# First loads in smaller pieces, in the order of their use and over two queues, with 20 warm-up matmuls

## The chip, the cores and the metric

The kernel runs on all 8 NeuronCores of one Trainium2 chip, the same program on each, and no core exchanges data with another. The metric is the device time in microseconds of the slowest core. Each core has TensorE (PE) for matmuls, VectorE (DVE), ScalarE (ACT), GpSimd (POOL), and SyncE (SP), which here only asks for transfers; 16 DMA engines per core carry the transfers between HBM and the core's memory.

## What is computed

Two blocks of cross attention and feed-forward on x (2 x 512 x 1024) with a context of 2 x 1024 x 1024, all residual:

```python
x = x + L0_xattn(layernorm(x), ctx)     # matmul of two fake-quantised operands
x = x + L0_ffn(layernorm(x))            # base weight + 8 LoRA experts, best 2 by a router
x = x + L1_xattn(layernorm(x), ctx)     # 32 query heads, 8 key/value heads of 128, rmsnorm on q and k, softmax
x = x + L1_ffn(layernorm(x))            # z = x A^T, gated by a router over 64 experts (16 taken), then B
```

The keys and values of the attention come from the context alone: `v = ctx @ v_proj_w.T`, `k = ctx @ k_proj_w.T`. So a core can begin with them before x has passed the first two steps, and the kernel does.

## The kernel before

Each core takes 128 query rows and the whole context of its batch entry. Matmuls run on pairs of f16 numbers: each f32 operand is split into a high part (ScalarE, a copy to f16, weights scaled by 64) and a low part (VectorE, operand minus high part), and a product is three matmuls per chunk of 128 contraction rows, `PASSES` high x high, high x low, low x high (L49).

The work of TensorE is a list of units (`UNITS`, L52). A unit is one product of a 128-row tile with a 1024 x 512 weight block: 8 chunks x 3 passes = 24 matmuls of 128x128 on 128x512. First come the units V: value block 0 for context tiles t = 0 to 7, then block 1; later K and Q. Three PSUM banks turn over (`UNIT_BANKS`, L59), so unit u waits until VectorE has read unit u-3 (`unit_used`, L1015).

A weight block is loaded in `PIECES` = 4 chunks (L33) of 128 x 1024 f32, 512 KB, into a ring of five stage buffers (`RING_W`); a context tile is 128 x 1024 f32, 512 KB, in a ring of three (`RING_T`). SyncE asks for all transfers, in one order written out by hand (L387 to L419): the start, then context tile 2 and weight chunks 2 and 3, small constants, x, then in turn the transposed context tiles 3 to 7 (`load_ctx_t`), the untransposed tiles (`load_ctx`) and weight chunks (`load_w`). It stands still wherever the buffer of a ring isn't free: tile t waits until tile t-3 has been split by VectorE (L379).

The start (`STARTS` = 2) covers tiles 0 and 1 and weight chunks 0 and 1, each in two halves of 128 x 512 f32 (256 KB): SyncE asks for tile 0a, chunk 0a, tile 0b, chunk 0b, tile 1a, chunk 1a, tile 1b, chunk 1b (L387 to L393). ScalarE (L551 to L559) and VectorE (L794 to L808) split them in that order. Behind this, ScalarE and VectorE handle, each in a fixed order, tile 2, chunks 2 and 3, tiles 3 and 4, then unit after unit: read unit u from PSUM (L488 on ScalarE, L698 on VectorE), then `between(u)` with the split of tile u+5 (L454, L632) and the rounding of an untransposed tile.

TensorE first runs `warm` (L986): `WARM_UP` = 9 matmuls on ones, which nothing reads. Then the first three units go chunk pair by chunk pair: (chunks 0, 1) of unit 0, of unit 1, (chunks 2, 3) of unit 0, of unit 1, then chunks 0 to 3 of unit 2, then chunks 4, 5 of all three, then 6, 7 (L1166 to L1169); each such step is 6 matmuls. Weight piece c holds chunks 2c and 2c+1. All later units run whole.

## Time and profile before

| what | us |
|---|---|
| median of 3 timed runs | 465.06 |
| lowest and highest of them | 438.26, 486.94 |
| span of the profiled execution, slowest core | 436.3 |
| spans of all cores in it | 432.9 to 436.3 |
| TensorE busy in that span | 417.1 |
| VectorE busy | 356.3 |
| ScalarE busy | 272.9 |

The profile is one execution, read on core 2, the slowest. Times of rows are microseconds from the first instruction of the core. L1023 is a line of the kernel above; a matmul record overlaps the one before it, so that 24 matmuls whose records are 379 ns long take 5.34 us together. The granted clock is the share of TensorE's full clock that the chip let through.

### The profile page before, as it was taken

Reading aid. Unit: us, or ns where it says so; the run is one execution under the profiler, and the core shown is the slowest. Engines: PE = TensorE matmul, PEld = TensorE weight load, DVE = VectorE, ACT = ScalarE, POOL = GpSimd, SP = SyncE. Lnnn points to the kernel's source line nnn. Section 1 sums busy time; section 2 is a strip of 40 time slices with the busy share of each in tenths; the row PEclk is TensorE's granted clock in tenths of the full one; section 3 lists DMA queues with packets and bytes.
Section 4 is the critical chain, followed back from the end, with each engine's and each line's share of the span. In section 5 each row is a group of like instructions: output and inputs, shape, how many; then the busy total and the mean of one; then the engine's idle time right before and its main releaser. Section 6 shows DMA issues by size and latency. Waiting matters only on the chain.

```text
span 436.3 us, 6071 instructions; the slowest of 8 cores (432.9 to 436.3 us)
## 1 busy us (share of the span) xinstructions
PE 417.1 (96%) x2163; PEld 216.9 (50%) x2164; DVE 356.3 (82%) x771; ACT 272.9 (63%) x533; POOL 7.8 (2%) x13
## 2 busy tenths in 40 slices
PE   4996999999999999999999999999999999999886
PEld 1442444454455445555554555554555555557363
DVE  2668799952599979799986989999998999888962
ACT  3428783402356644666637859888988888797610
POOL 1000000000000000000000000000000000000410
PEclk8899999999999999999999999999999999999969
DMA  7998587642187755487760342436453433345501
GB/s 162 329 284 284 178 259 202 137 144 55 47 189 194 186 159 142 112 189 177 189 159 2 98 96 80 113 98 153 127 154 98 124 118 96 109 127 153 145 2 48
DMA packets 18206, 62.36 MB, mean 143 GB/s; under 512 B 2304, under 2 KB 2432, under 8 KB 18176
## 3 DMA queue, kind: packets, MB, share of 16 engines
q1 hardware_dynamic: 18176, 61.98, 53.2%
q8 instruction: 17, 0.28, 0.3%
q14 instruction: 13, 0.11, 0.1%
HBM read 61.45 MB, written 0.52 MB: 142 GB/s over the span
## 4 chain that ended last, share of the span: by engine, by line
PE 80%; DVE 9%; DMA 7%; issue 1%; ACT 1%; SPq 0%; DVEq 0%; ACTq 0%
PE psum L1023 40%; PE psum L982 14%; PE psum L1100 9%; PE psum L1129 7%; PE psum L1115 6%; DMA v_mem<-in_ctx_t 5%; PE psum L1034 2%; DMA stage<-in_wblk 2%; PE psum L1142 1%; DVE w_mem L627 1%; DVE h L927 1%; DVE c_mem L900 1%; DVE c_mem L632 1%; DVE w_mem L834 1%; PE psum L1054 1%
## 5 line engine op out<-in xcount | busy, mean ns | idle before, releaser
L1023 PE MATMUL psum<-w_mem,c_mem 128*128 128x512 f16 x768 | 172.6, 383 | 9.1 <-DVE w_mem L807 4.9
L1023 PEld LDWEIGHTS psum<-w_mem,c_mem 128*128 128x128 f16 x768 | 75.2, 98 | 99.7 <-issue 7.5
L627 DVE SCALAR_TENSOR_TENSOR w_mem<-stage,w_mem 128x1024 f16<-128x1024 f32 x86 | 102.6, 1218 | 3.1 <-ACT w_mem L450 2.5
L450 ACT ACTIVATE w_mem<-stage 128x1024 f16<-128x1024 f32 x86 | 88.7, 1068 | 8.7 <-DMA stage<-in_wblk 8.7
L497 ACT ACTIVATE junk<-psum 128x128 bf16<-128x128 f32 x96 | 25.3, 281 | 50.1 <-PE psum L1023 50.1
L591 ACT ACTIVATE c_mem<-psum 128x512 f16<-128x512 f32 x64 | 34.7, 596 | 21.4 <-PE psum L1115 21.3
L1100 PE MATMUL psum<-k_mem,q_mem 128*128 128x512 f16 x192 | 46.7, 379 | 0.4 <-DVE stat L834 0.3
L834 DVE CUSTOM_DVE_ANT_0 w_mem<-psum,maskt 128x1024 f32<-128x1024 f32 x32 | 39.0, 1219 | 8.0 <-PE psum L1100 4.5
L982 PE MATMUL psum<-w_mem,h_mem 128*128 128x512 f16 x192 | 43.9, 379 | 1.5 <-DVE h_mem L852 0.7
L1023 PE MATMUL psum<-w_mem,ht 128*128 128x512 f16 x192 | 42.9, 379 | 0.0
L900 DVE TENSOR_TENSOR c_mem<-psum,c_mem 128x512 f16<-128x512 f32 x64 | 41.0, 682 | 1.0 <-ACT c_mem L591 0.9
L536 ACT ACTIVATE w_mem<-w_mem,stat 128x1024 f32<-128x1024 f32 x32 | 36.9, 1154 | 3.7 <-DVE stat L834 3.7
L1129 PE MATMUL psum<-c_mem,v_mem 128*128 128x512 f16 x168 | 38.5, 379 | 0.0
L1115 PE MATMUL psum<-ident,w_mem 128*128 128x128 f32 x256 | 33.2, 273 | 0.0
L1115 PEld LDWEIGHTS psum<-ident,w_mem 128*128 128x128 f32 x256 | 30.0, 140 | 6.2
L488 ACT ACTIVATE v_mem<-psum 128x512 f16<-128x512 f32 x16 | 9.4, 589 | 32.8 <-PE psum L1023 32.8
L1100 PEld LDWEIGHTS psum<-k_mem,q_mem 128*128 128x128 f16 x192 | 18.6, 98 | 21.7 <-DVE stat L834 0.6
L1023 PEld LDWEIGHTS psum<-w_mem,ht 128*128 128x128 f16 x192 | 18.8, 98 | 21.1
L982 PEld LDWEIGHTS psum<-w_mem,h_mem 128*128 128x128 f16 x192 | 18.6, 98 | 21.4 <-issue 2.4
L549 ACT ACTIVATE w_mem<-w_mem,stat 128x1024 f32<-128x1024 f32 x25 | 28.7, 1149 | 0.0
L698 DVE SCALAR_TENSOR_TENSOR v_mem<-psum,v_mem 128x512 f16<-128x512 f32 x16 | 11.0, 686 | 18.3 <-ACT v_mem L488 18.3
L1129 PEld LDWEIGHTS psum<-c_mem,v_mem 128*128 128x128 f16 x168 | 16.4, 98 | 16.7
(156 smaller groups left out, 390.6 us busy)
## 6 DMA issues: line engine op xcount, KB each, us to landing
stage<-in_wblk SPq DMA_DIRECT2D x94, 512.0 KB, 5.1
k_mem<-in_ctx_kn SPq DMA_DIRECT2D x8, 512.0 KB, 5.8
v_mem<-in_ctx_t SPq DMA_DIRECT2D x6, 512.0 KB, 11.9
v_mem<-in_ctx_t SPq DMA_DIRECT2D x4, 256.0 KB, 7.7
stage<-in_wblk SPq DMA_DIRECT2D x4, 256.0 KB, 8.1
stage<-in_wra SPq DMA_DIRECT2D x1, 544.0 KB, 6.8
xa<-in_x SPq DMA_DIRECT2D x1, 512.0 KB, 10.5
q_mem<-in_bias SPq DMA_DIRECT2D x1, 512.0 KB, 5.9
```

The costliest lines, as they stand in the source:

```text
L450: nc.scalar.activation(parts(q, 0), staged(q), ACT.Copy, scale=WSC).then_inc(w_hi, 1)
L536: nc.scalar.activation(prob[r], prob[r], ACT.Exp, bias=stat[:, 0, r:r + 1], scale=-1.0, accum_out=stat[:, 1, r:r + 1]).then_inc(exped, 1)
L549: nc.scalar.activation(prob[r], prob[r], ACT.Copy, scale=stat[:, 2, r:r + 1]).then_inc(normed[0], 1)
L591: nc.scalar.activation(pt[g % 2][0][:, 4 * c:4 * c + 4, i * P:(i + 1) * P], turn_bank[c].rearrange("p (k n) -> p k n", k=4), ACT.Copy).the ...
L627: nc.vector.scalar_tensor_tensor(parts(q, 1), staged(q), WSC, parts(q, 0), ALU.mult, ALU.subtract)\
L834: nc.vector.tensor_tensor_reduce(out=prob[r].rearrange("p (n w) -> p n w", n=2), in0=psum[:, score_bank(t):score_bank(t) + 2, :], in1=mask ...
L900: nc.vector.tensor_tensor(part[1], turn_bank[c].rearrange("p (k n) -> p k n", k=4), part[0], ALU.subtract).then_inc(p_lo, 1)
L982: ins = nc.tensor.matmul(dst, left[k][l], right[k][r], start=(first and k == 0 and (l, r) == PASSES[0]), stop=(last and k == n - 1 and (l, ...
L1023: ins = nc.tensor.matmul(bank[u % UNIT_BANKS], left, w[r][:, k, :], start=(k == 0 and (l, r) == PASSES[0]), stop=(k == KC - 1 and (l, r) = ...
L1100: ins = nc.tensor.matmul(bank[score_bank(t) + n], qt[l][:, t, :], kt[r][:, g, n * W512:(n + 1) * W512], start=((l, r) == PASSES[0]), stop= ...
L1115: ins = nc.tensor.transpose(turn_bank[c][:, j * P:(j + 1) * P], prob[t % RING_E][:, k * P:(k + 1) * P], ident[:, :])
L1129: ins = nc.tensor.matmul(value_bank(g), v[l][:, g // HG, k, g % HG * P:(g % HG + 1) * P], pt[g % 2][r][:, k, :], start=(k == 0 and (l, r) ...
```

## The change

The start is cut into ten pieces instead of eight, listed in `START` with kind, number, and first and last unit. The unit of a tile is 128 columns (one contraction chunk), that of a weight piece 512 columns (also one chunk): a tile comes in pieces of 256, 256 and 512 columns, a weight chunk pair in two pieces of 512. The order is that of TensorE's steps. SyncE asks for the tile pieces alone; the four weight pieces are asked for by ScalarE, ahead of its first split. ScalarE and VectorE split the ten pieces in the order of the list, and count them on one semaphore each (`start_hi`, `start_lo`); the other semaphores count from tile 2 and chunk 2 on. TensorE waits, chunk by chunk, for the piece that it needs. Tile 3 and tile 4 now wait for the piece that completes tile 0 and tile 1, which are the ninth and tenth in the list. The warm-up has 20 matmuls.

```diff
@@ -58,7 +58,16 @@
 NORMED = [u for u in range(NU) if UNITS[u][0] != "V"]
 UNIT_BANKS = 3
 STARTS = 2
-WARM_UP, WARM_NORM = 9, 12
+START = (("ct", 0, 0, 2), ("w", 0, 0, 1), ("w", 0, 1, 2), ("ct", 1, 0, 2), ("ct", 0, 2, 4), ("w", 1, 0, 1), ("w", 1, 1, 2),
+         ("ct", 1, 2, 4), ("ct", 0, 4, 8), ("ct", 1, 4, 8))
+WARM_UP, WARM_NORM = 20, 12
+
+
+def started(kind, n, last):
+
+    return 1 + max(i for i, (k, m, first, _) in enumerate(START) if (k, m) == (kind, n) and first <= last)
+
+
 LAST_UNIT = {(k, b): u for u, (k, b, _) in enumerate(UNITS)}
 
 
...
@@ -316,8 +324,16 @@
         def ctx_tile(l, t):
             return ctx_s[l][:, t, :, :].rearrange("p k n -> p (k n)")
 
-        def start_columns(half):
-            return slice(half * PIECE // 2, (half + 1) * PIECE // 2)
+        def start_columns(kind, first, last):
+
+            unit = W512 if kind == "w" else P
+            return slice(first * unit, last * unit)
+
+        def start_source(kind, n, first, last):
+            cols = start_columns(kind, first, last)
+            if kind == "ct":
+                return ct_f[n][:, cols], ctx_t[n, :, cols]
+            return staged(n)[:, cols], wblk[ITEMS[0][1], :, n * PIECE + cols.start:n * PIECE + cols.stop]
 
         def loads_before(n, ring):
 
@@ -325,7 +341,17 @@
 
         def lo_wait(eng, q):
 
-            eng.wait_ge(w_lo, q + 1)
+            if q < STARTS:
+                eng.wait_ge(start_lo, started("w", q, 1))
+            else:
+                eng.wait_ge(w_lo, q + 1 - STARTS)
+
+        def ct_wait(eng, t):
+
+            if t < STARTS:
+                eng.wait_ge(start_lo, started("ct", t, KC - 1))
+            else:
+                eng.wait_ge(ct_lo, t + 1 - STARTS)
 
         def split_wait(eng, name):
 
@@ -376,7 +402,7 @@
 
                 def load_ctx_t(t):
                     if t >= RING_T:
-                        sp.wait_ge(ct_lo, t - RING_T + 1)
+                        ct_wait(sp, t - RING_T)
                     sp.dma_start(ct_f[t % RING_T], ctx_t[t, :, :]).then_inc(ct_in[t % RING_T], 16)
 
                 def load_ctx(j):
@@ -384,13 +410,9 @@
                         sp.wait_ge(c2_done, j - RING_N + 1)
                     sp.dma_start(ctx_f[j % RING_N], ctx_kn[j, :, :]).then_inc(cn_in[j % RING_N], 16)
 
-                for n in range(STARTS):
-                    for half in range(2):
-                        cols = start_columns(half)
-                        sp.dma_start(ct_f[n][:, cols], ctx_t[n, :, cols]).then_inc(ct_start[n][half], 16)
-                        first = n * PIECE + half * PIECE // 2
-                        sp.dma_start(staged(n)[:, cols], wblk[ITEMS[0][1], :, first:first + PIECE // 2])\
-                            .then_inc(w_start[n][half], 16)
+                for i, piece in enumerate(START):
+                    if piece[0] == "ct":
+                        sp.dma_start(*start_source(*piece)).then_inc(start_in[i], 16)
                 for n in range(STARTS, PIECES):
                     if n < RING_T:
                         load_ctx_t(n)
@@ -548,15 +570,17 @@
                     act.wait_ge(recip, t + 1)
                     nc.scalar.activation(prob[r], prob[r], ACT.Copy, scale=stat[:, 2, r:r + 1]).then_inc(normed[0], 1)
 
-                for n in range(STARTS):
-                    for half in range(2):
-                        cols = start_columns(half)
-                        act.wait_ge(ct_start[n][half], 16)
-                        nc.scalar.activation(ctx_tile(0, n)[:, cols], ct_f[n][:, cols], ACT.Copy)\
-                            .then_inc(ct_hi if half else start_hi, 1)
-                        act.wait_ge(w_start[n][half], 16)
+                for i, piece in enumerate(START):
+                    if piece[0] == "w":
+                        act.dma_start(*start_source(*piece)).then_inc(start_in[i], 16)
+                for i, (kind, n, first, last) in enumerate(START):
+                    cols = start_columns(kind, first, last)
+                    act.wait_ge(start_in[i], 16)
+                    if kind == "ct":
+                        nc.scalar.activation(ctx_tile(0, n)[:, cols], ct_f[n][:, cols], ACT.Copy).then_inc(start_hi, 1)
+                    else:
                         nc.scalar.activation(parts(n, 0)[:, cols], staged(n)[:, cols], ACT.Copy, scale=WSC)\
-                            .then_inc(w_hi if half else start_hi, 1)
+                            .then_inc(start_hi, 1)
                 for n in range(STARTS, PIECES):
                     if n < RING_T:
                         ctx_high(n)
...
@@ -791,21 +815,15 @@
 
                 link.mark(nc.vector.memset(lg[:, :], -BIG))
                 link(nc.vector.memset(pick[:, :], -BIG))
-                for n in range(STARTS):
-                    for half in range(2):
-                        cols = start_columns(half)
-                        if half:
-                            dve.wait_ge(ct_hi, n + 1)
-                        else:
-                            dve.wait_ge(start_hi, 2 * n + 1)
+                for i, (kind, n, first, last) in enumerate(START):
+                    cols = start_columns(kind, first, last)
+                    dve.wait_ge(start_hi, i + 1)
+                    if kind == "ct":
                         nc.vector.tensor_tensor(ctx_tile(1, n)[:, cols], ct_f[n][:, cols], ctx_tile(0, n)[:, cols],
-                                                ALU.subtract).then_inc(ct_lo if half else start_lo, 1)
-                        if half:
-                            dve.wait_ge(w_hi, n + 1)
-                        else:
-                            dve.wait_ge(start_hi, 2 * n + 2)
+                                                ALU.subtract).then_inc(start_lo, 1)
+                    else:
                         nc.vector.scalar_tensor_tensor(parts(n, 1)[:, cols], staged(n)[:, cols], WSC, parts(n, 0)[:, cols],
-                                                       ALU.mult, ALU.subtract).then_inc(w_lo if half else start_lo, 1)
+                                                       ALU.mult, ALU.subtract).then_inc(start_lo, 1)
                 for n in range(STARTS, PIECES):
                     if n < RING_T:
                         ctx_low(n)
@@ -1005,18 +1023,18 @@
                     name = f"{kind}{b}"
                     w = blocks(name, KC)
                     new = u == 0 or (kind, b) not in [x[:2] for x in UNITS[:u]]
-                    if u < STARTS and chunks[-1] < KC // 2:
-                        pe.wait_ge(start_lo, 2 * u + 1)
+                    if u < STARTS and len(chunks) < KC:
+                        pe.wait_ge(start_lo, started("ct", u, chunks[-1]))
                     elif kind == "V" and b == 0:
-                        pe.wait_ge(ct_lo, t + 1)
+                        ct_wait(pe, t)
                     if name == "Q0":
                         pe.wait_ge(h_lo, 4)
                     if u >= UNIT_BANKS:
                         pe.wait_ge(unit_used, u - UNIT_BANKS + 1)
                     for k in chunks:
-                        if u == 0 and k < 2 * STARTS and k % 2 == 0:
-                            pe.wait_ge(start_lo, k + 2)
-                        elif (new and k % 2 == 0) or (u == 0 and k < 2 * STARTS):
+                        if u == 0 and k < 2 * STARTS:
+                            pe.wait_ge(start_lo, started("w", k // 2, k % 2))
+                        elif new and k % 2 == 0:
                             lo_wait(pe, FIRST[name] + k // 2)
                         for l, r in PASSES:
                             left = ht[l][:, k, :] if kind == "Q" else ctx_s[l][:, t, k, :]
```

## Rows read from the trace of the kernel before

**Rows 1.** The page: its first line.

```profile
span 436.3 us, 6071 instructions; the slowest of 8 cores (432.9 to 436.3 us)
```

**Rows 2.** Busy time by stretches of core 2; the first line names the columns.

```profile
core 2: us, PE busy (x) PEld busy (x) DVE busy (x) ACT busy (x) POOL busy (x), PEclk, DMA share, GB/s
0.00:49.00 49.00, 38.65 (x161) 15.93 (x161) 29.77 (x57) 23.99 (x29) 1.27 (x10) 0.93 0.82 244
49.00:404.00 355.00, 353.06 (x1854) 186.21 (x1856) 306.99 (x672) 239.24 (x491) 0.00 (x0) 1.00 0.52 136
...
5.20:9.70 4.50, 0.00 (x0) 0.00 (x0) 1.47 (x3) 1.78 (x3) 0.00 (x0) 0.85 0.95 182
9.70:15.00 5.30, 4.97 (x12) 1.61 (x13) 3.85 (x7) 4.05 (x6) 0.00 (x0) 0.50 1.04 325
15.00:20.00 5.00, 5.00 (x25) 2.19 (x24) 2.63 (x3) 2.11 (x2) 0.00 (x0) 0.99 0.99 351
...
28.30:34.00 5.70, 5.37 (x25) 2.26 (x24) 3.08 (x13) 1.70 (x2) 0.00 (x0) 1.00 1.02 354
```

**Rows 3.** Chain that ended last, core 2 before 52 us: start, us, what.

```profile
1.18 7.06 DMA stage<-in_wblk
...
10.30 11.42 DMA v_mem<-in_ctx_t
...
24.16 12.25 DMA v_mem<-in_ctx_t
...
49.04 2.96 PE psum L1023 x13
```

**Rows 4.** The same view of core 3.

```profile
16.50 14.83 DMA v_mem<-in_ctx_t
...
35.74 12.21 PE psum L1023 x48
```

**Rows 5.** Busy time of core 3 from 34 to 42 us, columns as in rows 2.

```profile
34.00:42.00 8.00, 6.25 (x22) 2.55 (x23) 7.14 (x10) 6.76 (x8) 0.00 (x0) 0.79 0.78 278
```

**Rows 6.** Timeline of core 2: start, us, engine, line, operation, count [idle before].

```profile
0.74 1.28 ACT L555 ACT_TABLE_LOAD   x1 [0.74 <-PEq L1308]
...
0.74 0.38 SPq L390 DMA_DIRECT2D v_mem<-in_ctx_t  x1
...
1.28 3.89 PE L989 MATMUL psum<-ones 128*128 128x512 f16 x9 [1.28 <-POOL off L431]
...
4.37 1.03 SPq L392 DMA_DIRECT2D stage<-in_wblk  x1
5.10 0.63 ACT L555 ACTIVATE c_mem<-v_mem 128x512 f16<-128x512 f32 x1 [3.08 <-DMA v_mem<-in_ctx_t]
...
9.76 1.44 PE L1023 MATMUL psum<-w_mem,c_mem 128*128 128x512 f16 x3 [4.59 <-DVE w_mem L807]
...
18.44 1.23 DVE L627 SCALAR_TENSOR_TENSOR w_mem<-stage,w_mem 128x1024 f16<-128x1024 f32 x1 [2.24 <-ACT w_mem L450]
...
25.48 1.06 ACT L454 ACTIVATE c_mem<-v_mem 128x1024 f16<-128x1024 f32 x1 [2.68 <-DMA v_mem<-in_ctx_t]
...
26.45 0.58 ACT L488 ACTIVATE v_mem<-psum 128x512 f16<-128x512 f32 x1
...
27.79 0.68 DVE L698 SCALAR_TENSOR_TENSOR v_mem<-psum,v_mem 128x512 f16<-128x512 f32 x1
...
28.61 5.34 PE L1023 MATMUL psum<-w_mem,c_mem 128*128 128x512 f16 x24 [0.28 <-DVE v_mem L698]
...
36.70 5.34 PE L1023 MATMUL psum<-w_mem,c_mem 128*128 128x512 f16 x24 [2.75 <-DVE v_mem L698]
```

**Rows 7.** Transfers of core 2 in 1.9 to 9.7, 5.2 to 9.7, 28.3 to 34 us.

```profile
DMA packets 697, 1.29 MB, mean 165 GB/s; under 512 B 68, under 2 KB 68, under 8 KB 697
...
DMA packets 446, 0.82 MB, mean 182 GB/s; under 512 B 46, under 2 KB 46, under 8 KB 446
...
DMA packets 546, 2.02 MB, mean 354 GB/s; under 512 B 58, under 2 KB 58, under 8 KB 544
```

More of the change, by code:

```diff
@@ L264, in build @@
         w_hi, w_lo = sem("w_hi"), sem("w_lo")
-        w_start, ct_start = ([[sem(f"{kind}_start{n}_{half}") for half in range(2)] for n in range(STARTS)]
-                             for kind in ("w", "ct"))
+        start_in = [sem(f"start_in{i}") for i in range(len(START))]
         w_scaled, pool_lo = sem("w_scaled"), sem("pool_lo")
@@ L625, in low @@
                 def low(q):
-                    dve.wait_ge(w_hi, q + 1)
+                    dve.wait_ge(w_hi, q + 1 - STARTS)
                     nc.vector.scalar_tensor_tensor(parts(q, 1), staged(q), WSC, parts(q, 0), ALU.mult, ALU.subtract)\
@@ L630, in ctx_low @@
                 def ctx_low(t):
-                    dve.wait_ge(ct_hi, t + 1)
+                    dve.wait_ge(ct_hi, t + 1 - STARTS)
                     nc.vector.tensor_tensor(ctx_tile(1, t), ct_f[t % RING_T],
```

## The prediction

> **What bounds the kernel now.** The page's first line comes first: all eight cores end between 432.9 and 436.3 us; core 2 is the slowest [rows 1]. Next the busy table by stretches. From 49 us to 404 us TensorE is busy 353.06 of 355.00 us at full clock; before 49 us it is busy only 38.65 us [rows 2]. So the middle is TensorE's own length, the change leaves it alone, and the question is by how much the moment shifts at which TensorE stops waiting. On core 2 that moment is 49.04 us.
>
> The chain of waits tells what that moment hangs on [rows 3]. Read it from below: TensorE starts at 49.04 at the end of 12.6 us of ScalarE and VectorE work, which began with the split of a context tile; that tile's transfer was asked for at 24.16 and landed 12.25 us later, at 36.41; its buffer came free through a transfer that was asked for at 10.30 and took 11.42 us. On core 3 the chain is the same in kind: a context tile is asked for at 16.50 and lands 14.83 us later, and TensorE runs 48 matmuls from 35.74 [rows 4]. A transfer of this size that takes 12 to 15 us stands in a queue. The stretches say so: in every stretch shown between 5.2 us and 34 us the DMA engines are busy 95 to 104% of the time [rows 2]. What has to move before the tile that lands at 36.41 is fixed by SyncE's order, some 17 blocks of half a megabyte, and the chain waits for that sum of bytes, not for the first matmul.
>
> The timeline shows the first matmul to be off that path. The first real matmul starts at 9.76, and the first three units end at 28.33 (28.61 less an idle time of 0.28); yet the first unit's result is read by ScalarE at 26.45 directly behind the split of tile 4 (25.48, waiting for its transfer), and by VectorE at 27.79, behind that tile's low half, and only then may the fourth unit start, at 28.61 [rows 6]. Then TensorE waits 2.75 us more, up to 36.70, again behind a tile that landed late [rows 6].
>
> **The change part by part.**
>
> *Eleven more warm-up matmuls.* The nine of before take 3.89 us from 1.28 [rows 6], 0.43 us each, the 1.2 GHz level; a real matmul at full clock takes 5.34/24 = 0.22 us [rows 6]. Twenty take between 9 x 0.43 + 11 x 0.22 = 6.3 us and 20 x 0.43 = 8.6 us, so they end between 7.6 and 9.9 us. Their cover is the wait for the first weights, up to 9.76. They may hold the first real matmul back by a few tenths. What they give: from 9.7 to 15 us the granted clock was 0.50, the 1.2 GHz level, after 4.5 us in which TensorE did nothing [rows 2]. Twelve matmuls at 0.43 instead of 0.22 us cost 2.5 us; the most the warm-up returns is this.
>
> *Earlier first weights.* The first weight piece was the second request on SyncE's queue (1.18 us) and landed at about 8.24, where the chain has its end [rows 3]. After, ScalarE asks for it at its start. Between nothing and 2.2 us (9.76 less the earliest end of the warm-up, 7.6) can be won for the first real matmul. ScalarE's four requests cost between 0.38 us each, as SyncE's first, and 1.03, as its eighth; I take the first, since ScalarE's queue is empty. Its table load of 1.28 us comes behind them and is done at 0.74 + 4 x 0.38 + 1.28 = 3.5 us (6.1 at the other end); ScalarE waited until 5.10 [rows 6], so this is covered, or costs 1 us at the front, off the path.
>
> *What TensorE's gain meets.* The 36 matmuls on the first two weight chunks come before the third chunk is needed. That chunk is split by VectorE until 18.44 + 1.23 = 19.67 [rows 6]. It lies behind the same bytes as before, so it does not come earlier. Then 36 matmuls remain: 36 x 0.22 = 8.0 us at full clock, end at 27.7 instead of 28.33. A gain of at most 2.5 + 2.2 us at the front shrinks to 0.7 us here. And this 0.7 us meets the reads at 26.45 and 27.79, which stand behind tile 4's transfer: the fourth unit still starts at about 28.6. On the path: 0.
>
> *The pieces' splits.* Ten pieces instead of eight, four of them half as wide. With 0.63 us for 512 columns on ScalarE and 0.68 on VectorE [rows 6], and a half piece between half and all of that, ten pieces take between 5.0 and 6.3 us against 5.0, and between 5.4 and 6.8 against 5.4. At most 1.4 us, beside the transfers: before, the two engines stood waiting for these pieces (3.08 us ahead of ScalarE's first). On the path: 0.
>
> *Buffers released later.* Tile 3's load waits until tile 0 is split completely: the third of VectorE's splits before, so that the request went out at 10.30 [rows 3], and the ninth now. SyncE's queue stands in order behind that wait, all context and weight loads after it too. Five to six operations of about 0.6 us from the first weight piece put the release at 11 to 13 us. At 10.3 us SyncE has asked for about 4.2 MB (the start, tile 2, two chunks, x), and 1.29 MB had arrived by 9.7 [rows 7]; the other 2.8 MB at 325 to 351 GB/s [rows 2] keep the engines busy for another 8 us, to 18 us. A release at 13 us is hidden; cover is lost at 18 us, and from there each microsecond costs one.
>
> *The transfer engines.* The bytes are the same. The requests are not: 512 packets of 1 KB take the place of 256 of 2 KB. The trace of before has no such packets in number, so I bound their price. In 5.2 to 9.7 us the engines moved 400 packets above 512 bytes, mostly of 2 KB, in 16 x 4.5 x 0.95 = 68.7 us of engine time, 172 ns each; in 28.3 to 34 us packets of 4 KB took 16 x 5.7 x 1.02 / 488 = 191 ns [rows 2, 7]. A packet of half the size costs hardly less, by that. Upper bound: 256 packets more at 172 ns on 16 engines, 2.75 us, in front of every later tile. Lower bound in proportion to bytes: 0. The early rate is low for another reason, though: 182 GB/s at 95% busy against 351 GB/s at 99% ten microseconds later [rows 2], so two queues with other packets in flight could raise it. Bound of the gain: 1.29 MB at 351 GB/s is 3.7 us instead of the 7.8 us from 1.9 to 9.7, that is 4.1 us. I take 0, between the two, because both bounds need the engines to treat the start in a way of which the rows show no half.
>
> The Trainium skill (DMA: Bandwidth & Descriptors, "Why small descriptors are slow (HBM only)") gives a packet a fixed overhead of about 3 cycles beside one per 32 bytes. An estimate from it: 2 x 35 cycles for two packets of 1 KB against 67 for one of 2 KB, 4.5%, on 256 packets of 172 ns 0.12 us; by it the sum stays as it is. The rows of 2 KB and 4 KB at nearly one price don't agree with that page.
>
> **Sum.** Path: 0 from TensorE, 0 from the splits, 0 from the releases, 0 (+2.75 to -4.1) from the engines. The profiled span stays 436.3 us. The lowest of the three timed runs, 438.26, lies 2.0 us over that span; with this the time is **438.3 us**. The median of the runs shown is 465.06: the three runs of one kernel lie 48.7 us apart, more than any price above, and the profiled execution stands at their lower end.
>
> **The rivals.**
>
> *Two queues fill the engines sooner.* Place: the first 9.7 us. For it speaks the low rate while the engines are called busy, against it that SyncE had all eight requests out by 5.4 us [rows 6] and the engines were busy 95% right then: what was missing was not requests. All later tiles land up to 4.1 us earlier: 434.2 us. The Trainium skill (same page, "Issuing engines are not separate DMA queues") says that requests of several engines run on the same 16 DMA engines and save only issue time. By that rule 1.18 - 0.74 = 0.44 us of issue would be won for the first weights, and this rival would fall; the 95% agree.
>
> *Smaller packets cost as much as larger ones* (the other side). Place: the DMA engines, from the first request until 9.7 us; price 2.75 us in front of the tiles that the chains of both cores wait for: 441.0 us. It decides as soon as a packet of 1 KB takes more than half of the 172 ns of one of 2 KB. For it speak 172 and 191 ns for sizes a factor of two apart.
>
> *The clock falls once more.* TensorE now reaches its data waits earlier and waits longer before the third chunk (up to 19.67) and before the fourth and fifth unit. On core 3 the granted clock was 0.79 in 34 to 42 us [rows 5], and the 48 matmuls from 35.74 took 12.21 us instead of 2 x 5.34 = 10.68 [rows 4, 6]. Such a loss is on the path only where TensorE's run directly follows the last late tile, as on core 3; a further one is 1.5 us: 439.8 us.
>
> **How the numbers follow.** No change on the path (within 1 us, 437.3 to 439.3): 0.50. Two queues: 0.18. Dearer packets: 0.18. Clock: 0.06. The remaining 0.08 is for what moves the time by over 2% (8.7 us, which is about what a measurement of this kernel can tell from no change). Faster by that much would need nearly all of the 49.00 - 38.65 = 10.35 us in which TensorE stands before 49 us [rows 2]; 0.04. Slower by that much would need packets three times as dear, or a release at 27 us instead of 18; 0.04. Hence faster 0.04, same 0.92, slower 0.04. The cases alone give 434.2 to 441.0. As the time is taken in the same way as that of before, whose median is 465.06, the range's upper end is that median with the dearest case on it, 467.8: 434 to 468.
>
> **What the profile would show.** Right: first weight piece split before 7 us and first real matmul at 7.6 to 9.9, granted clock near 1 in 9.7 to 15 us; TensorE idle before the third chunk; tile 4's split still near 25.5 and tile 6's near 36.4 on core 2, and TensorE's unbroken run from about 49. Tile splits all about 2.7 us later with more packets by 9.7 us: the packet rival. All 2 to 4 us earlier at a rate above 250 GB/s in the first 10 us: the queue rival. A clock of 0.5 between 13 and 37 us: the third. The prediction is wrong if TensorE's run from 49 us moves while those tiles' landings do not.

## The result, and the profile after

| | before | after |
|---|---|---|
| median of 15 executions each, us | 439.93 | 440.77 |
| lowest, us | 437.20 | 439.74 |
| ratio, after to before (95%) | | 1.004 (1.0026 to 1.0053) |
| profiled span, us (slowest of 8 cores) | 436.3 (432.9 to 436.3) | 438.2 (432.0 to 438.2) |

The changed kernel is slower by 0.3 to 0.5%, less than the 2% that counts as a change and more than the uncertainty. The medians stand over all executions; those with a disturbed clock are left out of the ratio and of every average over cores below.

The page's first line, and its DMA queues (packets, MB, share of the time of 16 engines):

```profile
span 438.2 us, 6100 instructions; the slowest of 8 cores (432.0 to 438.2 us)
...
DMA packets 18494, 62.36 MB, mean 142 GB/s; under 512 B 2336, under 2 KB 2976, under 8 KB 18464
...
q1 hardware_dynamic: 17888, 60.93, 45.5%
q10 hardware_dynamic: 576, 1.05, 1.2%
```

The slowest core is another one, and the span of the cores is wider: 6.2 us from the fastest to the slowest against 3.4 [rows 1]. A second queue (q10, ScalarE's) carries the first weights, 1.05 MB. Core 6, the slowest, by stretches (columns as in [rows 2]):

```profile
5.20:9.70 4.50, 3.44 (x12) 1.13 (x10) 0.40 (x1) 1.54 (x3) 0.00 (x0) 1.00 0.91 155
9.70:15.00 5.30, 3.89 (x18) 1.66 (x19) 4.04 (x9) 3.73 (x8) 0.00 (x0) 1.00 1.03 327
15.00:20.00 5.00, 2.37 (x12) 0.93 (x11) 2.19 (x3) 1.69 (x2) 0.00 (x0) 1.00 0.96 289
...
28.30:34.00 5.70, 5.30 (x25) 2.26 (x24) 4.13 (x13) 0.90 (x2) 0.00 (x0) 1.00 0.97 321
...
49.00:404.00 355.00, 352.75 (x1849) 185.23 (x1848) 305.25 (x672) 238.97 (x492) 0.00 (x0) 1.00 0.45 137
```

The granted clock in 9.7 to 15 us is 1.00 (the upper level, 2.4 GHz) where it was 0.50 on core 2 before [rows 2]: the 20 warm-up matmuls, which end at 8.65, leave 2.38 us up to the first real one at 11.02, where the nine of before left 4.59 [rows 6]. Cores 3 to 7 show 1.00 there, cores 0 to 2 show 0.68 to 0.73. TensorE does 18 matmuls in that stretch instead of 12, and then only 12 instead of 25 in the next five microseconds. From 49 us on hardly anything has changed (352.75 us busy against 353.06).

The timeline of core 6 shows where the gain went (start, us, what; in brackets the idle time before it and what ended it):

```profile
0.73 4.10 ACTq L575 DMA_DIRECT2D stage<-in_wblk  x4
...
1.28 7.37 PE L1007 MATMUL psum<-ones 128*128 128x512 f16 x20 [1.28 <-POOL off L453]
...
4.86 1.28 ACT L580 ACT_TABLE_LOAD   x1 [4.86 <-issue]
...
8.77 0.42 ACT L580 ACTIVATE c_mem<-v_mem 128x256 f16<-128x256 f32 x1 [2.63 <-DMA v_mem<-in_ctx_t]
9.52 0.63 ACT L582 ACTIVATE w_mem<-stage 128x512 f16<-128x512 f32 x1 [0.33 <-DMA stage<-in_wblk]
...
11.02 5.60 PE L1041 MATMUL psum<-w_mem,c_mem 128*128 128x512 f16 x24 [2.38 <-DVE w_mem L825]
...
15.30 0.33 SPq L406 DMA_DIRECT2D v_mem<-in_ctx_t  x1
...
19.25 2.76 PE L1041 MATMUL psum<-w_mem,c_mem 128*128 128x512 f16 x12 [2.63 <-DVE c_mem L656]
...
22.46 7.93 PE L1041 MATMUL psum<-w_mem,c_mem 128*128 128x512 f16 x36 [0.44 <-DVE w_mem L651]
...
27.66 1.06 ACT L476 ACTIVATE c_mem<-v_mem 128x1024 f16<-128x1024 f32 x1 [2.68 <-DMA v_mem<-in_ctx_t]
...
38.90 5.34 PE L1041 MATMUL psum<-w_mem,c_mem 128*128 128x512 f16 x24 [2.77 <-DVE v_mem L722]
39.27 1.06 ACT L476 ACTIVATE c_mem<-v_mem 128x1024 f16<-128x1024 f32 x1 [2.09 <-DMA v_mem<-in_ctx_t]
```

TensorE waits 2.63 us for tile 2, 0.44 for the third weight chunk, 2.77 before the fifth unit. Tile 4's split starts at 27.66 (25.48 on core 2 before, [rows 6]), tile 6's at 39.27. The end follows the tiles, by the chain that ended last (start, us, what):

```profile
7.79 13.52 DMA stage<-in_wblk
...
26.46 12.78 DMA v_mem<-in_ctx_t
39.27 1.06 ACT c_mem L476
...
51.88 2.32 PE psum L1041 x10
```

It runs through transfers as before, and TensorE's unbroken run begins at 51.88 instead of 49.04 [rows 3]. But this is core 6. Its neighbour core 7 is the fastest, with 432.0 us. The transfers of both in 1.9 to 9.7 us, core 6 first:

```profile
DMA packets 710, 0.96 MB, mean 123 GB/s; under 512 B 67, under 2 KB 413, under 8 KB 710
...
q10 hardware_dynamic: 328, 0.61, 54.6%
q1 hardware_dynamic: 382, 0.35, 25.9%
...
DMA packets 1213, 1.74 MB, mean 223 GB/s; under 512 B 128, under 2 KB 622, under 8 KB 1213
...
q10 hardware_dynamic: 543, 0.99, 65.4%
q1 hardware_dynamic: 670, 0.75, 28.9%
```

The same program got 0.96 MB on one core and 1.74 MB on the other. The megabytes of cores 0 to 7 in this stretch:

```
before       1.47 1.27 | 1.29 1.48 | 1.53 1.25 | 1.52 1.25    each pair 2.74 to 2.78
after        1.75 1.27 | 0.98 1.70 | 1.34 1.69 | 0.96 1.74    each pair 2.68 to 3.03
after again  1.02 1.74 | 1.68 1.32 | 1.04 1.74 | 1.72 1.00    each pair 2.72 to 3.00
```

In these three profiles the pairs 0+1, 2+3, 4+5, 6+7 have almost constant sums, and after the change the split inside a pair is uneven, with another winner in another execution (core 0 had 1.75, then 1.02). A core's share and its span go together: the more bytes by 9.7 us, the shorter (correlation -0.85 after, -0.67 in the repeat, some 5 us of span per MB in both; -0.26 before). These are eight cores in each profile, and no run changes the split alone, so that the split lengthens the span is argued from this, not shown. The first real matmul comes at 8.35 to 9.70 us on the six other cores and at 11.02 and 11.08 on cores 6 and 2, which got least. The tiles follow: tile 6's split starts at 39.27 and 39.49 on these two and at 34.34 and 34.63 on cores 7 and 3, with a mean over the cores of 36.8 against 36.0 before.

### The profile page after: what moved, and what is told of

Its sections match the earlier page's. It is cut to its first block, busy times and chain, and to the rows that moved or that the text cites. A ratio compares the mean times of both kernels' runs of the same rounds, so it can differ in the third digit from the quotient of the medians.

```text
span 438.2 us, 6100 instructions; the slowest of 8 cores (432.0 to 438.2 us)
## 1 busy us (share of the span) xinstructions
PE 417.7 (95%) x2175; PEld 217.0 (50%) x2175; DVE 356.1 (81%) x773; ACT 272.9 (62%) x535; POOL 7.8 (2%) x13
## 3 DMA queue, kind: packets, MB, share of 16 engines
q10 hardware_dynamic: 576, 1.05, 1.2%
## 4 chain that ended last, share of the span: by engine, by line
PE 80%; DVE 9%; DMA 6%; SPq 2%; issue 1%; ACT 1%; DVEq 0%; ACTq 0%
PE psum L1041 39%; PE psum L1000 13%; PE psum L1118 8%; PE psum L1147 7%; PE psum L1133 6%; DMA stage<-in_wblk 3%; DMA v_mem<-in_ctx_t 3%; PE psum L1052 2%; DVE w_mem L651 1%; PE psum L1160 1%; SPq L415 1%; DVE h L945 1%; DVE c_mem L918 1%; DVE c_mem L656 1%; DVE w_mem L852 1%
## 5 line engine op out<-in xcount | busy, mean ns | idle before, releaser
L1041 PE MATMUL psum<-w_mem,c_mem 128*128 128x512 f16 x768 | 170.5, 379 | 10.6 <-DVE v_mem L722 5.0
```

Of the source, the lines that this page charges most:

```text
L1041: ins = nc.tensor.matmul(bank[u % UNIT_BANKS], left, w[r][:, k, :], start=(k == 0 and (l, r) == PASSES[0]), stop=(k == KC - 1 and (l, r) = ...
```

## The experiments

Two quantities are needed: the mean span of all cores, and how far the slowest lies above it, since the metric is the slowest core's time. Each row stands against the executions of the kernel before made beside it, whose mean span was 435.2 to 435.9 us, with the slowest 1.7 us above. "n" is the number of executions that the row rests on. "Queues" says who asks for the first loads, "rows" is the row size of the first pieces, "asked" when the load of tile 3 is asked for (mean of the cores, one profile), "tile 6" when its split starts.

| run | n | queues | rows, KB | ratio (95%) | mean core, us | slowest above mean, us | asked, us | tile 6, us |
|---|---|---|---|---|---|---|---|---|
| before | 11 to 26 | 1 | 2 | 1 | 0 | 1.7 | 10.47 | 36.0 |
| e1_warm20 | 10 | 1 | 2 | 1.0001 (0.9989 to 1.0012) | -0.19 | 1.81 | 10.36 | 36.4 |
| e10_late_release | 8 | 1 | 2 | 1.0002 (0.9989 to 1.0016) | -0.08 | 1.90 | 14.84 | 36.3 |
| e3_one_queue | 2 | 1 | 1, 2 | 1.0019 (0.9992 to 1.0045) | +0.53 | 1.97 | 13.94 | 37.9 |
| e6_whole | 4 | 1 | 4 | 0.9952 (0.9936 to 0.9967) | -2.23 | 1.73 | 8.35 | 35.0 |
| e8_whole_w_late | 5 | 1 | 4 | 0.9912 (0.9898 to 0.9927) | -3.99 | 1.59 | 8.55 | 30.2 |
| e4b_two_queues | 12 | 2 | 2 | 0.9988 (0.9974 to 1.0003) | -1.77 | 2.86 | 10.59 | 34.5 |
| e5_halves_two_queues | 12 | 2 | 2 | 1.0010 (0.9996 to 1.0023) | -0.71 | 2.67 | 16.14 | 35.9 |
| e9_release_early | 11 | 2 | 1, 2 | 1.0025 (1.0013 to 1.0037) | -0.46 | 3.25 | 11.94 | 35.8 |
| after_again | 7 | 2 | 1, 2 | 1.0032 (1.0011 to 1.0053) | +0.08 | 3.12 | 14.38 | 36.4 |
| e7_whole_two_queues | 12 | 2 | 4 | 0.9966 (0.9948 to 0.9983) | -2.51 | 2.54 | 11.19 | 34.1 |
| e11_whole_two_queues_w_late | 4 | 2 | 4 | 0.9924 (0.9899 to 0.9948) | -3.51 | 1.92 | 10.88 | 30.3 |

Cores of one execution aren't independent, and kernels without an effect (e1, e10) come out within 0.2 us of before; steps of some tenths of a microsecond are not interpreted.

**The warm-up alone.** The kernel before with one line changed.

```diff
-WARM_UP, WARM_NORM = 9, 12
+WARM_UP, WARM_NORM = 20, 12
```

> The kernel before with 20 warm-up matmuls instead of 9, nothing else. Theory A (with two queues the two cores of a pair share the early transfers more unevenly, 0.96 and 1.74 MB by 9.7 us in the changed kernel against 1.25 to 1.53 before, and the slowest core sets the time): same as before within 0.3 us, since the transfers are those of before. Theory B (a packet of 1 KB costs as much as one of 2 KB): same. Theory C (the longer warm-up itself costs, by the clock or by delaying the first units): the 1.7 us of the changed kernel, 440.

Measured: 1.0001. Eleven more warm-up matmuls neither cost nor bring anything, though the granted clock in 9.7 to 15 us was 0.68 to 1.00 here and 0.50 to 0.58 on seven of the eight cores before.

**The changed kernel from one queue.** SyncE asks for all ten pieces, in their order.

```diff
-                    if piece[0] == "ct":
-                        sp.dma_start(*start_source(*piece)).then_inc(start_in[i], 16)
+                    sp.dma_start(*start_source(*piece)).then_inc(start_in[i], 16)
...
-                for i, piece in enumerate(START):
-                    if piece[0] == "w":
-                        act.dma_start(*start_source(*piece)).then_inc(start_in[i], 16)
```

> The changed kernel with all ten start pieces asked for by SyncE in the order of the list; ScalarE asks for none. Theory A: the loss of 1.7 us goes, time of before (438.3) or a little less. Theory B: the loss stays, 440 or more, and fewer bytes than before have arrived by 9.7 us on every core. A release of tile 0 that comes too late would leave the loss in place too, with transfers idle between 10 and 20 us.

Measured: 1.0019, from two executions. The mean core is the slowest of all variants, +0.53 us, and the slowest core is only 1.97 above it. Cores 7 and 0, the least and the most that arrived in 1.9 to 9.7 us:

```profile
DMA packets 724, 1.00 MB, mean 129 GB/s; under 512 B 72, under 2 KB 397, under 8 KB 724
...
DMA packets 1004, 1.44 MB, mean 184 GB/s; under 512 B 103, under 2 KB 504, under 8 KB 1004
```

The mean over the cores is 1.27 MB against 1.38 before: with the small pieces in the new order, and still one queue, less arrives early. In 1.9 to 4 us the mean core received 110 GB/s against 188 before. Taking the second queue away is no cure: the mean core is 0.45 us above that of the changed kernel, too little to read from two executions, though it gives back the closeness of the cores.

**The second queue alone.** The kernel before, with the four weight halves asked for by ScalarE ahead of its splits.

```diff
-                        first = n * PIECE + half * PIECE // 2
-                        sp.dma_start(staged(n)[:, cols], wblk[ITEMS[0][1], :, first:first + PIECE // 2])\
-                            .then_inc(w_start[n][half], 16)
...
+                for n in range(STARTS):
+                    for half in range(2):
+                        first = n * PIECE + half * PIECE // 2
+                        act.dma_start(staged(n)[:, start_columns(half)], wblk[ITEMS[0][1], :, first:first + PIECE // 2])\
+                            .then_inc(w_start[n][half], 16)
```

> The kernel before, its eight halves of 256 KB and 9 warm-ups, but the four weight halves asked for by ScalarE. Theory A: slower by 1 to 2 us, with a wider spread between the cores' tile landings. Theory B: the same as before, because no packet is smaller. If two queues fill the engines sooner: faster by up to 4 us.

Only one execution could be compared (436.47 us), so the kernel was run again.

> The kernel before with its four weight halves asked for by ScalarE, once more, since the earlier run gave one comparable time (436.47) with an average core at 433.9 us against 435.8 before. If two queues shorten the average core by about 1.9 us and spread the cores at the same time, with 2 KB rows the slowest core still gains: ratio 0.994 to 0.997. Theory A as first put (two queues alone cause the loss): ratio 1.002 to 1.004.

Measured: 0.9988, with the mean core 1.77 us faster and the slowest 2.86 above the mean instead of 1.74. That two queues by themselves make the kernel slower is refuted. They move more by 9.7 us (1.52 MB on average against 1.38), and they take most of the gain back by spreading the cores.

The edit does a second thing: with four requests fewer on SyncE's queue, tile 2 is asked for earlier, at 3.47 us against 6.08 on the mean over the cores. Core 2 before, then here:

```profile
5.44 1.05 SPq L380 DMA_DIRECT2D v_mem<-in_ctx_t  x1
...
2.58 1.46 SPq L380 DMA_DIRECT2D v_mem<-in_ctx_t  x1
```

How much of the 1.77 us is this, and how much the second queue, no run separates.

**Two queues, the new order, but halves.** The changed kernel with eight pieces of 2 KB rows.

```diff
-START = (("ct", 0, 0, 2), ("w", 0, 0, 1), ("w", 0, 1, 2), ("ct", 1, 0, 2), ("ct", 0, 2, 4), ("w", 1, 0, 1), ("w", 1, 1, 2),
-         ("ct", 1, 2, 4), ("ct", 0, 4, 8), ("ct", 1, 4, 8))
+START = (("ct", 0, 0, 4), ("w", 0, 0, 1), ("w", 0, 1, 2), ("ct", 1, 0, 4), ("w", 1, 0, 1), ("w", 1, 1, 2),
+         ("ct", 0, 4, 8), ("ct", 1, 4, 8))
```

> The changed kernel with the tiles' first halves whole: eight pieces of 256 KB with 2 KB rows in the new order, two queues, 20 warm-ups; against the changed kernel only the four pieces with 1 KB rows are gone. Theory B (the price is that of the 1 KB rows): the loss of 0.4% turns into the gain of two queues, ratio 0.994 to 0.998. If the order, the later release of tile 0 or the unevenness of two queues costs: 1.002 to 1.004, as in the changed kernel.

Measured: 1.0010, mean core -0.73. Against the changed kernel (+0.08) this prices the 1 KB rows, with the two pieces more, at about 0.8 us, although tile 3 is asked for later here (16.14 us against 14.38). Against the second queue alone (-1.77) it prices the new order, with its later release, at 1.1 us. On core 1 the request went out at 17.99; columns as in [rows 2]:

```profile
16.00:20.00 4.00, 3.45 (x14) 1.16 (x13) 3.24 (x5) 3.99 (x6) 0.00 (x0) 0.91 0.75 277
```

There the transfer engines were 75% busy: a request at 18 us is too late on that core. On core 3 (17.65 us) they were 65% busy in this stretch, on cores 0 and 5 (16.27 and 16.22) 85 and 83%, on the four others (14.51 to 16.44) 95 to 102%. In the changed kernel no core is below 97%. So part of this run's loss is a late release that the changed kernel does not have, and 0.8 us for the 1 KB rows is too low by that part.

**Whole pieces from one queue.** As the changed kernel from one queue, with four pieces of 4 KB rows.

```diff
-START = (("ct", 0, 0, 2), ("w", 0, 0, 1), ("w", 0, 1, 2), ("ct", 1, 0, 2), ("ct", 0, 2, 4), ("w", 1, 0, 1), ("w", 1, 1, 2),
-         ("ct", 1, 2, 4), ("ct", 0, 4, 8), ("ct", 1, 4, 8))
+START = (("ct", 0, 0, 8), ("w", 0, 0, 2), ("ct", 1, 0, 8), ("w", 1, 0, 2))
```

> The changed kernel with the start in four whole pieces of 512 KB (rows of 4 KB), all asked for by SyncE, order tile 0, chunk 0, tile 1, chunk 1, and 20 warm-ups. Theory B, carried on to larger packets: the early rate rises from 165 GB/s towards 300, tile 6 lands 2 to 3 us earlier than before, time 435 to 437 although the first matmul starts later. Theory A: time of before, 438, since the bytes are the same and one queue asks for them.

Measured: 0.9952, faster than before. Core 0 in 1.9 to 9.7 us:

```profile
DMA packets 410, 1.52 MB, mean 195 GB/s; under 512 B 39, under 2 KB 39, under 8 KB 410
```

Before, the 1.48 MB of core 3 took 804 packets in this stretch; here 1.52 MB took 410. The mean over the cores rose from 1.38 to 1.58 MB. Splitting the first loads at all, as the kernel before does, costs 2.2 us on the mean core. Three things differ at once and were not separated: the larger rows (279 GB/s on the mean core in 1.9 to 4 us against 188), four requests fewer in front of tile 2, which is asked for at 2.71 us instead of 6.08, and the release of tile 0's buffer, 2.1 us earlier.

**Whole pieces from two queues.** The changed kernel with the four pieces of e6_whole, the weights asked for by ScalarE.

> Four whole pieces (4 KB rows) with the two weight pieces asked for by ScalarE. If both gains add (whole pieces -2.1 us, two queues -1.9 us on the average core): ratio 0.991. If the engines are already filled by 4 KB rows: 0.995, as with whole pieces in one queue.

Measured: 0.9966, mean core -2.52, the slowest 2.54 above it. Again the second queue spreads the cores (2.54 against 1.73), and it helps the mean by only 0.3 us beside e6_whole: for the metric nothing is left of it.

**Later weight chunks behind the tiles.** e6_whole, with the loads of the second block of weights moved from between the tiles to behind the loop.

```diff
-                    if n:
-                        load_w(PIECES + n - 1)
+                for q in range(PIECES, 2 * PIECES):
+                    load_w(q)
```

> Four whole pieces in one queue, and weight chunks 4 to 7, which are needed from 42 us on, asked for behind context tile 7 instead of between the tiles: two blocks of half a megabyte less in front of tile 6. If the time hangs on the bytes in front of the late context tiles: 2 x 0.52 MB at about 0.32 MB per us is 3.3 us less, ratio near 0.988, at least below 0.993; tile 6 is split near 32 us instead of 35. If another chain takes over (the buffers' releases, ScalarE's and VectorE's own work): 0.995, as without the move.

Measured: 0.9912, the fastest of all (median 434.86 us). The first line of its page, then the chain and two stretches of its slowest core, core 1:

```profile
span 433.1 us, 6082 instructions; the slowest of 8 cores (429.0 to 433.1 us)
```

```profile
14.03 10.84 DMA v_mem<-in_ctx_t
...
27.68 8.89 DMA stage<-in_wblk
36.59 1.07 ACT w_mem L470
...
45.99 10.09 PE psum L1036 x46
```

```profile
0.00:49.00 49.00, 43.12 (x186) 18.83 (x187) 32.02 (x57) 26.50 (x29) 1.26 (x10) 0.97 0.89 267
49.00:404.00 355.00, 353.28 (x1858) 186.41 (x1857) 307.71 (x673) 238.07 (x490) 0.00 (x0) 1.00 0.49 135
```

Tile 6's split starts 4.8 us earlier than in e6_whole (30.2 against 35.0), and TensorE does, without the warm-up, 166 matmuls before 49 us (186 less 20) instead of 152 on the slowest core before (161 less 9, [rows 2]). The time fell by less, 1.8 us on the mean core: the chain now goes through the weight chunk that was moved (split at 36.59). Bytes in front of the late tiles were what set the end here; moving them pays until they are late themselves.

**The same from two queues.** e7_whole_two_queues with that move.

> Whole pieces, two queues, weight chunks 4 to 7 asked for behind context tile 7. If the gain of the late weight chunks (ratio 0.991) and that of a second queue add: 0.988. If the wider spread between the cores eats the second queue's gain again, as with whole pieces alone (0.9966 against 0.9952): 0.991 to 0.993.

Measured: 0.9924 (0.9899 to 0.9948). It doesn't beat the one-queue version, and here the slowest core lies only 1.92 above the mean, although the pairs share as unevenly as in the other kernels with two queues (1.48 beside 2.05 MB on cores 2 and 3). With the weights out of the way an early lead in bytes counts for less: about 2 us of span per MB.

**The later release alone.** The kernel before, with SyncE made to wait, ahead of its loop over the tiles, until all start pieces are split.

```diff
                 sp.dma_start(xa[:, :], x).then_inc(x_in, 16)
+                sp.wait_ge(w_lo, STARTS)
                 for n in range(KT - RING_T):
```

> The kernel before with one wait more: SyncE asks for context tile 3 and all that follows only when the whole start has been split, at about 14 us instead of 10.4, which is when the changed kernel asks for it. The prediction held that requests already made keep the engines busy up to 18 us: then ratio 1.000. If the transfer engines run short between 13 and 20 us, as their bytes in the halves kernel with two queues suggest (1.19 MB against 1.51 in 16 to 20 us): tile 6 about 1 us later, ratio 1.002 to 1.003.

Measured: 1.0002. Core 3's request for tile 3 and its stretch behind it (columns as in [rows 2]):

```profile
14.64 0.33 SPq L380 DMA_DIRECT2D v_mem<-in_ctx_t  x1
```

```profile
16.00:20.00 4.00, 4.00 (x19) 1.67 (x17) 0.91 (x2) 1.09 (x2) 0.00 (x0) 1.00 1.00 387
```

Asked for 4.4 us later on the mean core, with engines 100% busy until 20 us, nothing is lost. In the kernel before, a release at 15 us is hidden.

**Small pieces with an earlier release.** The changed kernel with its ten pieces in an order that completes tile 0 first.

```diff
-START = (("ct", 0, 0, 2), ("w", 0, 0, 1), ("w", 0, 1, 2), ("ct", 1, 0, 2), ("ct", 0, 2, 4), ("w", 1, 0, 1), ("w", 1, 1, 2),
-         ("ct", 1, 2, 4), ("ct", 0, 4, 8), ("ct", 1, 4, 8))
+START = (("ct", 0, 0, 2), ("w", 0, 0, 1), ("w", 0, 1, 2), ("ct", 0, 2, 4), ("ct", 0, 4, 8), ("ct", 1, 0, 2), ("w", 1, 0, 1),
+         ("w", 1, 1, 2), ("ct", 1, 2, 4), ("ct", 1, 4, 8))
```

> The changed kernel with its ten pieces, two queues and 20 warm-ups, but all three pieces of tile 0 ahead of tile 1 in the list, so that tile 0's buffer comes free after the fifth split instead of the ninth. If the late release is the larger part of the loss: tile 3 asked for at 11 us instead of 14, average core back to that of two queues with 2 KB rows (-1.8 us against before), ratio 0.999 to 1.000. If the 1 KB rows alone cost: ratio stays 1.003 to 1.004.

Measured: 1.0025; with tile 3 asked for at 11.94 us the kernel is about as slow as the changed one (1.0032), so its late release is not the main cause. Cores 0 and 1 in 1.9 to 9.7 us:

```profile
DMA packets 707, 1.05 MB, mean 135 GB/s; under 512 B 66, under 2 KB 323, under 8 KB 707
...
DMA packets 1285, 1.92 MB, mean 246 GB/s; under 512 B 137, under 2 KB 595, under 8 KB 1285
```

The pair shares as unevenly as in the changed kernel. The mean over the cores is 1.53 MB, no less than the 1.52 of e4b_two_queues with its 2 KB rows: with two queues the price of the small pieces doesn't show in the bytes by 9.7 us.

**The changed kernel once more**, beside the last ones.

> The changed kernel as it is, beside the others on one chip: 1.003 to 1.005 of before, average core about 0.3 us below before and cores spread more widely (standard deviation 2.4 us against 1.5).

Measured: 1.0032 (1.0011 to 1.0053), median 440.25 us.

## Why the prediction was wrong, and where it was right

The forecast was no change within 1 us; measured was 0.4% of about 438, 1.8 us more, the other way than the queue rival and short of the packet rival's 2.75. The range and the 0.92 for a change under 2% held.

**The step that failed** is the last of the path: "0 (+2.75 to -4.1) from the engines. ... I take 0, between the two, because both bounds need the engines to treat the start in a way of which the rows show no half." The causes of both bounds act, at once. On the mean core, along one path of edits:

```
second queue, tile 2 asked for earlier      -1.8   (e4b_two_queues)
new order, with its later release           +1.1   (e5 less e4b)
1 KB rows, with two pieces more             +0.8   (after_again less e5)
sum, by construction that of after_again    +0.1
```

So for the mean core the 0 came out nearly right, as the sum of three terms of which I had put two at nothing and one not at all; that is luck. Another path gives other steps: with ten pieces the second queue is worth 0.45 us (after_again less e3), with whole ones 0.3. What was missing is a cause that no term held: I worked on one core, and took whatever the engines do for a common shift. The two cores of a pair share what arrives, and with a second queue they share it unevenly. The slowest core lay 1.66 us above the mean before (436.83 less 435.17) and 3.12 after (438.37 less 435.25). That gives 1.46 of the 1.54 us by which the slowest core lost; the mean gives the other 0.08. The runs tie the spread to the second queue: 1.6 to 2.0 us in every kernel with one queue, whatever its pieces, and 2.5 to 3.3 in those with two, save e11 (1.92, where the weights were also moved late) and the single execution of e4_two_queues (1.41). The split inside the pairs goes with it: in 1.9 to 9.7 us the two cores of a pair differ by 0.13 to 0.24 MB on average in all six profiles with one queue, and by 0.38 to 0.75 in all eight with two. What makes a pair share unevenly was not found; that the loser is another core in another execution speaks against a fixed disadvantage.

*Two queues.* Forecast as a rival: at most -4.1 us for all. Measured with halves: -1.8 on the mean core, -0.7 on the slowest (436.29 against 436.95), its interval reaching past 1. Against it I had held that the engines were 95% busy. That figure did not exclude it: in the first 10 us busy engines moved 123 to 223 GB/s on two cores of one execution. The Trainium skill (DMA: Bandwidth & Descriptors, "Issuing engines are not separate DMA queues") would leave only the issue time. I had priced it at the 0.44 us of the first weights; but all four requests that leave SyncE's queue are issue time saved, and they bring tile 2's request forward by 2.6 us in e4b_two_queues. So the mean core's 1.8 doesn't contradict that page. In the changed kernel, with six requests still ahead of it on SyncE, tile 2 is asked for at 5.83 us, only 0.25 earlier than before. The same page ("Measured (HBM→SBUF, 128 partitions, SWDGE, issued from GpSimd)") says that two cores which stream from one memory at once get about half of it each, some 358 GB/s. In the kernel before the halves roughly agree (1.25 to 1.53 MB), and with two queues the runs show 0.96 beside 1.74 MB; but no core comes near that rate in this stretch (123 to 224 GB/s after the change), so what the pair shares here stays open.

*Small packets.* Bounds 0 to 2.75 us; measured 0.8 by e5_halves_two_queues and 1.3 between e4b_two_queues and e9_release_early, which differ in order too. If all of it is packets, 0.8 us on 16 engines for 256 packets more is an estimate of 50 ns a packet (1.3 us: 81), not 172 and not 0. The other direction gives the like: 4 KB rows instead of 2 KB save 512 packets of the 2 MB, and e6_whole's 2.2 us on 16 engines is 69 ns for each, earlier requests included. The rival's condition is that a packet of half the size takes more than half of the old packet's 172 ns, that is more than 86. With 172 for one of 2 KB against two of x, and 2x less 172 equal to 50 to 81, x is 111 to 127, so by these estimates it was met. The estimate of 0.12 us after the Trainium skill (same page, "Why small descriptors are slow (HBM only)") is too low by a factor of about 7 to 11, if the order costs nothing.

*Order and release.* The release was forecast at 11 to 13 us, hidden until 18. It came at 14.09 on average (15.30 on core 6). Hidden it was, as far as e10_late_release (14.84 us, 1.0002) and e9_release_early tell. That cover lasts until 18 is wrong for e5_halves_two_queues: after requests at 16.2 us engines were 83 to 85% busy, at 17.99 75%. The 1.1 us between e4b and e5 is order and a release at 16.14 together, and they were not separated. I had given the new order no price at all.

*Right.* The clock (1.00 in 9.7 to 15 us on five of the eight cores) and its worth, nothing (e1_warm20). The gain at TensorE's front was eaten by the waits behind it (2.63 us for tile 2, 2.77 before the fifth unit). The clock rival is not what made the difference: core 6, the slowest, kept 1.00 throughout its first 49 us. On cores 1, 2, 3 and 5 the granted clock fell to 0.79 to 0.84 in 34 to 42 us, and core 2 (437.6 us, second slowest) took 12.21 us for its 48 matmuls there; before, cores 3, 4 and 5 showed 0.79, and in after_again three cores 0.79 to 0.84. The splits cost nothing that shows.

*Wrong in detail.* ScalarE's four requests took 4.10 us on core 6 and 4.04 on core 2, near the dear end (4 x 1.03), and 1.85 to 2.44 on the six others, above the 1.5 that I took. On core 6 the table load ended at 6.14, its upper end of 6.1, and the first weight piece was split at 9.52 and not before 7; only core 0 did that (6.84). The first real matmul came at up to 11.08 us, later than the 7.6 to 9.9, on the cores that got the least. Tile 4 stood at 27.66 and not near 25.5 on the slowest core: by the list of signs that is the packet rival's mark, while on core 7 tile 6 came 2 us earlier than before (34.34 against 36.39). The signs took all cores for alike.

## What to carry to other kernels

Where a program runs on all cores and its time is the slowest core's, look at every core and at pairs of cores: a change that leaves the mean alone can still lengthen the time by spreading the cores. First loads in smaller pieces can pay only if the end of the chain hangs on the first piece; here it hung on the bytes ahead of later tiles, so fewer and larger pieces (0.9952) and moving loads that aren't needed yet behind those that are (0.9912) gained where smaller pieces lost. When two unknown effects with opposite signs are bounded, a sum near zero is not a reason to expect none of either.

## What the runs showed of the hardware that I had not expected

- In the profiles before, after and after_again both cores of a pair together received 2.68 to 3.03 MB in 1.9 to 9.7 us, whether their first loads went through one queue or two, but the division went from 1.25 and 1.53 at its most uneven to 0.96 and 1.74, with a winner that changes between executions.
- In that stretch the engines of cores 6 and 7 after the change were 81 and 94% busy at 123 and 223 GB/s, while from 16 to 20 us 387 GB/s was seen at 100% (e10_late_release). Busy shares there say little about bytes.
- Four requests on ScalarE's queue, with nothing ahead of them there, took 1.85 to 4.10 us on the eight cores after the change (0.46 to 1.03 each), most on the two cores that received least, and ScalarE's table load came behind them.
